# A four-layer graph network on one core: products, additions and target squares in another order

### Which function is being tuned?

```python
def L0(x, src, dst, ea):                 # W1, b1, W2, b2, gamma, beta
    msg = relu(x[src] + ea)
    h = x + segment_sum(msg, dst)
    h = x + relu(h @ W1 + b1) @ W2 + b2
    return (h - h.mean(0)) * rsqrt(h.var(0) + 1e-5) * gamma + beta
def L1(x):    # relu(sum over edges and self loops of norm * (x @ W.T + b)[row])
def L2(x):    # the mean of x over each segment of nodes, given back to each node
def L3(x):    # graph convolution to 128 columns, then @ W_lin + b_lin
x = layernorm(x + L0(x)); x = layernorm(x + L1(x))
x = layernorm(x + L2(x)); x = layernorm(x + L3(x))   # x: 10000 x 512, float32
```

### What does the change do?

In the first layer TensorE takes three of a group's four first products ahead of the sums over edges, where it had one; VectorE makes the targets apart from the additions, does most additions first, and adds the squares behind the totals; ScalarE's order follows. At its end ScalarE takes a square root and VectorE a reciprocal where GpSimd took a power; TensorE spreads the columns without diagonal matrices, and ScalarE copies `cB`. In the second layer's product stage the weights are loaded behind two tiles, and their low parts are made later in VectorE's order. In the stage after it GpSimd clears the first buffers only and VectorE the others. In the last stage ScalarE makes the targets of the first kind, as a square and a relu, where VectorE compared, and the lags are changed.

```diff
--- before.py
+++ after.py
                     pipe(pool, [(gather, 0, 0), (gather, 0, 1)], NQ, 2)
-                    pool.wait_ge(bn_var, 1)
-                    nc.gpsimd.tensor_tensor(col[:, 3, :], col[:, 1, :], power_of[:, 1:2].to_broadcast([P, DC]),
-                                            ALU.pow).then_inc(bn_pow, 1)
...
+
+                    def hotA(q, v, r, u):
+                        t = Q * q + u
                         wait(dve, agg_done, t + 1 - Q)
                         V.tensor_scalar(ohA[:, u, :], iota[:], dlA[:, bass.ds(t, 1)], None, ALU.is_equal)
...
+
+                    def hotB(q, v, r, h):
                         wait(dve, agg_done, Q * q + 2 * h + 2 - Q)
                         V.tensor_tensor(ohB[:, h, :, :], iota_pair, rest_keys(q * 2 + h), ALU.is_equal)
...
-                    pipe(dve, [(with_x, 1, 0), (low_g, 2, 0), (addA, 0, 0), (with_x, 1, 1), (lowA, 0, 0),
-                               (low_g, 2, 1), (addB, 0, 0), (addA, 0, 1), (low_g, 2, 2), (lowB, 0, 0),
-                               (lowA, 0, 1), (with_x, 1, 2), (low_g, 2, 3), (with_x, 1, 3),
-                               (low_h, 1, 0), (addA, 0, 2), (low_h, 1, 1), (residual, 2, 0), (lowA, 0, 2),
-                               (total, 2, 0), (addB, 0, 1), (total_of_squares, 2, 0), (low_h, 1, 2), (residual, 2, 1),
-                               (lowB, 0, 1), (total, 2, 1), (addA, 0, 3), (total_of_squares, 2, 1), (low_h, 1, 3),
-                               (residual, 2, 2), (lowA, 0, 3), (total, 2, 2), (residual, 2, 3), (total, 2, 3),
-                               (total_of_squares, 2, 2), (total_of_squares, 2, 3)], NQ, 2)
+                    pipe(dve, [(addA, 0, 0), (addB, 0, 0), (low_g, 2, 0), (addA, 0, 1), (low_g, 2, 1),
+                               (addA, 0, 2), (with_x, 1, 0), (low_g, 2, 2), (hotA, 0, 0), (lowA, 0, 0),
+                               (with_x, 1, 1), (low_g, 2, 3), (with_x, 1, 2), (with_x, 1, 3), (hotB, 0, 0),
+                               (low_h, 1, 0), (hotA, 0, 1), (lowA, 0, 1), (low_h, 1, 1), (lowB, 0, 0),
+                               (residual, 2, 0), (total, 2, 0), (hotA, 0, 2), (lowA, 0, 2), (addB, 0, 1),
+                               (low_h, 1, 2), (residual, 2, 1), (total, 2, 1), (total_of_squares, 2, 0),
+                               (hotB, 0, 1), (lowB, 0, 1), (addA, 0, 3), (low_h, 1, 3), (total_of_squares, 2, 1),
+                               (residual, 2, 2), (total, 2, 2), (hotA, 0, 3), (lowA, 0, 3), (residual, 2, 3),
+                               (total, 2, 3), (total_of_squares, 2, 2), (total_of_squares, 2, 3)], NQ, 2)
...
                     step(V.tensor_scalar(mean, psA[0][:, 0:DC], 1.0 / N, None, ALU.mult))
-                    step(V.tensor_scalar(var, psA[0][:, DC:2 * DC], 1.0 / N, EPS, ALU.mult, ALU.add))
+                    step(V.tensor_scalar(var, psA[0][:, DC:2 * DC], 1.0 / N, None, ALU.mult))
                     step(V.tensor_tensor(tmp_, mean, mean, ALU.mult))
                     V.tensor_tensor(var, var, tmp_, ALU.subtract).then_inc(bn_var, 1)
 
                     step(V.tensor_tensor(mean, mean, b2, ALU.add))
                     step(V.tensor_tensor(c_, b2, mean, ALU.subtract))
                     dve.wait_ge(bn_pow, 1)
-                    step(V.tensor_tensor(a_, pow_, gamma, ALU.mult))
+                    step(V.reciprocal(tmp_, pow_))
+                    step(V.tensor_tensor(a_, tmp_, gamma, ALU.mult))
                     step(V.tensor_tensor(c_, c_, a_, ALU.mult))
-                    step(V.tensor_tensor(c_, c_, beta, ALU.add))
-
-                    for i in range(2):
-                        for c in range(DC):
-                            last_one = V.tensor_scalar(sq[:, i, c * P:(c + 1) * P], ident[:], col[:, 4 + i, c:c + 1],
-                                                       None, ALU.mult)
-                    last_one.then_inc(bn_diag, 1)
+                    V.tensor_tensor(c_, c_, beta, ALU.add).then_inc(bn_diag, 1)
                     dve.wait_ge(bn_rows, 1)
                     V.tensor_copy(aB[:], psT[0][:, :])
-                    V.tensor_copy(cB[:], psT[1][:, :])
...
-                    pipe(act, [(relus, 2, 0), (highA, 0, 0), (relus, 2, 1), (highB, 0, 0), (relus, 2, 2),
-                               (highA, 0, 1), (relus, 2, 3), (high_h, 1, 0), (high_h, 1, 1), (highA, 0, 2),
-                               (squares, 2, 0), (highB, 0, 1), (high_h, 1, 2), (squares, 2, 1), (high_h, 1, 3),
+                    pipe(act, [(relus, 2, 0), (relus, 2, 1), (relus, 2, 2), (highA, 0, 0), (relus, 2, 3),
+                               (highA, 0, 1), (highB, 0, 0), (high_h, 1, 0), (high_h, 1, 1), (highA, 0, 2),
+                               (squares, 2, 0), (high_h, 1, 2), (squares, 2, 1), (highB, 0, 1), (high_h, 1, 3),
                                (highA, 0, 3), (squares, 2, 2), (squares, 2, 3)], NQ, 2)
+                    act.wait_ge(bn_var, 1)
+                    nc.scalar.activation(col[:, 3, :], col[:, 1, :], ACT.Sqrt, bias=power_of[:, 0:1]).then_inc(bn_pow, 1)
+                    act.wait_ge(bn_rows, 2)
+                    nc.scalar.activation(cB[:], psT[1][:, :], ACT.Copy)
...
-                    pipe(pe, [(first, 2, 0), (sums, 1, 0), (first, 2, 1), (sums, 1, 1), (first, 2, 2), (first, 2, 3),
-                              (sums, 1, 2), (sums, 1, 3), (turn, 1, 0), (turn, 1, 1), (second, 2, 0), (turn, 1, 2),
+                    pipe(pe, [(first, 2, 0), (first, 2, 1), (first, 2, 2), (sums, 1, 0), (first, 2, 3),
+                              (sums, 1, 1), (sums, 1, 2), (sums, 1, 3), (turn, 1, 0), (turn, 1, 1), (second, 2, 0), (turn, 1, 2),
                               (second, 2, 1), (turn, 1, 3), (second, 2, 2), (second, 2, 3)], NQ, 2)
...
                     pe.wait_ge(bn_diag, 1)
                     for i in range(2):
-                        last_one = mm(psT[i][:, :], ones[:], sq[:, i, :], start=True, stop=True)
-                    last_one.then_inc(bn_rows, 1)
+                        for c in range(DC):
+                            last_one = mm(psT[i][:, c * P:(c + 1) * P], col[:, 4 + i, c:c + 1].to_broadcast([P, P]),
+                                          ident[:], start=True, stop=True)
+                        last_one.then_inc(bn_rows, 1)
...
                 def _(sp):
-                    sp.dma_start(w_stage, wt.rearrange("(c p) n -> p c n", p=P)).then_inc(w_ld[0], 16)
-                    sp.dma_start(bB, b.to_broadcast([P, D])).then_inc(w_ld[1], 16)
-
                     def load_d(t, u, r):
+                        if isinstance(t, int) and t == 2:
+                            sp.dma_start(w_stage, wt.rearrange("(c p) n -> p c n", p=P)).then_inc(w_ld[0], 16)
+                            sp.dma_start(bB, b.to_broadcast([P, D])).then_inc(w_ld[1], 16)
                         wait(sp, da_in, t + 1 - Q)
                         if not isinstance(t, int):
                             sp.wait_ge(w_lo, 2)
...
                     V.tensor_scalar(pick[:], pick[:], two[:, 1:2], None, ALU.add).then_inc(pick_in, 1)
-                    dve.wait_ge(w_hi, 1)
-                    V.tensor_tensor(wp[:, 1, :, :], w_stage, wp[:, 0, :, :], ALU.subtract).then_inc(w_lo, 1)
-                    dve.wait_ge(w_hi, 2)
-                    low_half = slice(P // 2, P)
-                    V.tensor_tensor(bp[low_half, :], X[low_half, NT - DC - 1, :], bp[low_half, :], ALU.subtract).then_inc(w_lo, 1)
                     dve.wait_ge(pick_in, 4)
+
+                    def low_parts(t, u, r):
+                        if not (isinstance(t, int) and t == 0):
+                            return
+                        dve.wait_ge(w_hi, 2)
+                        V.tensor_tensor(wp[:, 1, :, :], w_stage, wp[:, 0, :, :], ALU.subtract).then_inc(w_lo, 1)
+                        low_half = slice(P // 2, P)
+                        V.tensor_tensor(bp[low_half, :], X[low_half, NT - DC - 1, :], bp[low_half, :], ALU.subtract
+                                        ).then_inc(w_lo, 1)
...
-                    pipe(dve, [(shift, 3), (offsets, 5), (aggregate, 4), (sum_, 3), (low, 7), (statistics, 3)], NT, U)
+                    pipe(dve, [(shift, 3), (offsets, 5), (aggregate, 4), (sum_, 3), (low, 7), (statistics, 3), (low_parts, 6)], NT, U)
...
                     tp.on_gpsimd(pool)
-                    pool.memset(gA[:], 0.0).then_inc(clear, 1)
-                    pool.memset(gB[:], 0.0).then_inc(clear, 1)
+                    pool.nop().then_inc(pass_done, 1)
+                    pool.memset(gA[:, 0:2, :], 0.0).then_inc(clear, 1)
+                    pool.memset(gB[:, 0:1, :], 0.0).then_inc(clear, 1)
                     pool.wait_ge(clear, 2)
...
                         wait(pool, agg_done, t + 2 - G)
+                        if isinstance(t, int) and t in (2, Q):
+                            pool.wait_ge(clear_rest, t)
                         wait(pool, idx_in, r * (G // Q) + u // Q + 1)
...
```

(38 more changed lines are left out.)

### Where does the old version spend its time?

The page is one execution under the profiler, slowest core; times in us unless marked ns, Lnnn a source line. Parts: engine busy times, 40 slices in busy tenths (PEclk is TensorE's granted clock), DMA queues, the critical chain, the costliest instruction groups (busy, mean ns, idle before and its releaser), DMA issues. The chain is left out here.

```text
span 1765.6 us, 32831 instructions
## 1 busy us (share of the span) xinstructions
PE 1530.1 (87%) x6701; PEld 1066.0 (60%) x6701; DVE 1452.7 (82%) x3233; ACT 907.0 (51%) x1732; POOL 937.8 (53%) x1077
## 2 busy tenths in 40 slices
PE   4731599999999999938999996999998999969996
PEld 2311488888888888726877874333334777745443
DVE  8875698888888888559999992899996888848887
ACT  5931345445454544315666764688872333314545
POOL 4614775554455540025655653766623777767662
PEclk9965799999999999968999998999998999989999
DMA  1004365545445442126766772755631111125554
GB/s 44 0 6 136 105 192 153 170 137 158 142 146 169 140 142 71 48 102 198 233 219 218 229 224 101 213 191 191 192 114 47 50 50 49 50 58 169 172 170 161
DMA packets 152321, 236.45 MB, mean 134 GB/s; under 512 B 30372, under 2 KB 61716, under 8 KB 152273
## 3 DMA queue, kind: packets, MB, share of 16 engines
q1 hardware_dynamic: 119568, 169.01, 30.1%
q0 software_dynamic: 32704, 66.92, 13.1%
HBM read 203.24 MB, written 68.20 MB: 154 GB/s over the span
## 5 line engine op out<-in xcount | busy, mean ns | idle before, releaser
L1042 PE MATMUL psU<-w2p,gT 128*128 128x512 f32 x960 | 239.5, 402 | 2.2 <-DVE gT L889 2.2
L1032 PE MATMUL psG<-hT,w1p 128*128 128x512 f32 x960 | 234.7, 397 | 5.4 <-DVE hT L884 5.4
L1315 PE MATMUL n_psU<-wt_parts,n_xT 128*128 128x512 f32 x960 | 234.9, 393 | 0.0
L1032 PEld LDWEIGHTS psG<-hT,w1p 128*128 128x128 f32 x960 | 181.5, 189 | 49.2 <-issue 5.8
L1315 PEld LDWEIGHTS n_psU<-wt_parts,n_xT 128*128 128x128 f32 x960 | 181.4, 189 | 38.2
L1042 PEld LDWEIGHTS psU<-w2p,gT 128*128 128x128 f32 x960 | 176.9, 189 | 41.5 <-DVE gT L889 2.7
L784 POOL DMA_INDIRECT gA<-in_x,slotidx x80 | 93.8, 1173 | 170.8 <-issue 158.9
L1195 POOL TENSOR_TENSOR X<-X,aB 128x512 f32 (+1 forms) x80 | 114.9, 1442 | 30.9 <-DMA X<-d_dram 30.7
L991 ACT ACTIVATE sq<-ds,real 128x512 f32<-128x512 f32 x80 | 58.0, 725 | 125.3 <-DVE ds L897 125.3
L1388 POOL DMA_INDIRECT n_gA<-table,n_idx x80 | 86.6, 1083 | 57.1 <-issue 54.8
L1657 ACT ACTIVATE n_xT<-n_psT 128x512 f32<-128x512 f32 x80 | 47.8, 597 | 115.3 <-PE n_psT L1682 115.3
(11 more groups left out here) (330 smaller groups left out, 3940.0 us busy)
## 6 DMA issues: line engine op xcount, KB each, us to landing
xs<-in_x SPq DMA_DIRECT2D x80, 256.0 KB, 3.8
d_dram<-ds SPq DMA_DIRECT2D x80, 256.0 KB, 3.2
X<-d_dram SPq DMA_DIRECT2D x80, 256.0 KB, 3.5
n_x<-in_x SPq DMA_DIRECT2D x80, 256.0 KB, 3.0
table<-n_h SPq DMA_DIRECT2D x80, 256.0 KB, 3.2
n_y<-table SPq DMA_DIRECT2D x80, 256.0 KB, 2.9
out_x<-n_xo SPq DMA_DIRECT2D x80, 256.0 KB, 2.1
n_rid<-rid_dram SPq DMA_DIRECT2D x80, 64.0 KB, 2.9
```

Source lines behind the costliest of these rows:

```text
L1032: last_one = mm(psG[m % 2][:, :], w1p[:, i, c, f], hT[:, j, c, :], start=c + i + j == 0, stop=c + i == DC)
L1042: last_one = mm(psU[u % 2][:, :], gT[:, i, c, f], w2p[:, j, c, :], start=c + i + j == 0, stop=c + i == DC)
L1315: last_one = mm(psU[u % 2][:, :], xT[:, u % 2, i, f], wp[:, j, c, :], start=False, stop=c + i == DC)
```

### How fast was the old version?

| what | value |
|---|---|
| profiled execution | 1767.39 us |
| its span | 1765.6 us |
| first layer, steady part | 1.00 of the clock granted to TensorE |
| TensorE busy over the span | 1530.1 us, 87% |
| VectorE | 1452.7 us, 82% |
| ScalarE | 907.0 us, 51% |
| GpSimd | 937.8 us, 53% |

### Faster or slower?

The edit saved 0.63% of the run time.

The changed kernel takes 1756.85 us (median of four runs, 1753.77 to 1759.56) beside 1768.59 us for the kernel before: a ratio of 0.9937, with a 95% interval of 0.9908 to 0.9966. The profiled execution has a span of 1752.0 us, for 1765.6 before. It is faster, by 11.7 us where 26 were forecast; the two profiled executions lie 13.6 us apart.

What follows compares the result with a forecast made beforehand. The prediction took TensorE to bound the first layer's steady part and expected gains elsewhere: 3 + 6 + 4 + 13 = 26 us off 1767, so 1741 us, in a range of 1722 to 1757.

Steps and rivals of the forecast that it cites:

- Nothing, give or take 5 us: First layer, steady part: TensorE is busy all 360 us and keeps every matmul, so VectorE's new order changes nothing, within 5 us.
- 13 us from the last stage: Last stage: targets moved from VectorE to ScalarE, about 0.16 of 0.32 us a tile remaining as gain, over 80 tiles 13 us.
- 3 us at the end of the first layer: End of first layer: diagonal products leave VectorE (1.66 us), second row copy on ScalarE, square root for power; about 3 us saved.
- 4 at the third stage: Third stage's start: GpSimd clears only a quarter of gA before its first gather, VectorE the rest; 4 us saved with gB.
- 6 us at the start of the second layer: Second layer's start: tiles go first, the weights' load and split on VectorE behind them; an estimated 6 us saved.
- The way named for a slower outcome: First layer: TensorE runs dry 1.2 us in each of 20 groups, last stage gains nothing; 1778 us, chance of slower 0.04.

### Why the prediction had the direction right and the size wrong

The main cause of the measured gain is the last stage. With its part of the change alone the kernel took 1749.94 us, for 1766.47 before, and the stage 188.2 for 203.5 us. In this stage TensorE waited for VectorE's targets, and the new kernel waits less: 3.5 us of 120 ahead of a tile's first sum, for 8.9. The main cause of the miss is the first layer: with its three orders put back the changed kernel took 1744.74 us instead of 1756.85, and the layer ended 10.3 us earlier.

- **"Nothing, give or take 5 us" from the first layer, since TensorE is busy there all the time and keeps every matmul: wrong, and this is the step that failed.** It cost 9.9 us: 4.6 at the start, and 5.3 from the first product to the end, where a group of four tiles took 28.07 us instead of 27.75. The work was the same; the time at which VectorE empties an accumulator was not. TensorE sums over edges into two accumulators by turns, so the third and fourth sums of a group need the first two emptied. VectorE's queue runs in order, and the new order put the first emptying behind the next group's third addition, which at the start waits for a gather, and the second behind a part of `g` that waits for TensorE and ScalarE. With TensorE's order put back and only these two steps moved up the kernel took 1742.95 us and a group 27.75 us again, and the first product started at 205.65 instead of 209.37 us, with the additions still early and the squares still late. Even so the layer's column sums start at 764.06 us, for 763.39 before the change: the rest of VectorE's and ScalarE's new orders gained nothing there.
- **The share of each order.** In the changed kernel TensorE's own order also produced the gap: three sums stood in a row, and VectorE stood idle and began the emptying at 421.63 us, just after the second sum was done, 0.84 us ahead of the start of the fourth. Putting TensorE's order back alone left groups at 28.02 us and gave 1.2 us, since VectorE's order then held the same accumulator back. So VectorE's order by itself is enough, by that run. That TensorE's order by itself would be too is read from the changed kernel's trace; VectorE's early emptying under TensorE's new order was not tried.
- **A busy row was read as a bound that nothing can move.** TensorE's 360.00 us of 360 became 359.47, while it did 1645 matmuls instead of 1662. The profile models where a matmul ends: rows of 0.39 us overlap where matmuls follow at 0.23 us, and almost fill a distance of 0.42 too, so the busy time hid the gaps. The start of each group shows them. The Trainium skill, Perfetto Trace Analysis, "Matmuls", says that independent groups should rotate through different PSUM banks (here the accumulators) so that the emptying of one overlaps the next. This trace agrees as far as it goes: the sums do rotate, but with two accumulators and one emptying late the rotation still stalls, 0.42 us between matmuls that otherwise follow at 0.23.
- **13 us from the last stage: the size was right, in part by luck.** The stage shortened by 14.2 us in the changed kernel, by 15.3 alone. That taking the targets off VectorE would cut TensorE's wait came out. The forecast let half of the targets' 0.32 us a tile remain as a gain, on the ground that ScalarE nearly fills, and no row led to the half. ScalarE did not fill: 90.31 us busy of 120, while 102 had been forecast for a stretch with fewer tiles. The sum of 0.8 us a tile overstates it, since neighbouring operations overlap: ScalarE's five groups in the stretch add up to 111.6 us. What holds the stage at its new length was not tested.
- **3 us at the end of the first layer and 4 at the third stage: right.** 2.9 and 3.6 us by the two traces. At the first, 1.7 us came from the diagonal matrices; the square root took 0.30 us where the power took 1.05, but the reciprocal behind it took back 0.18.
- **6 us at the start of the second layer: wrong, a smaller miss than the first layer's; 0.6 us to its first product.** The forecast counted the weights' split as off the path. It stayed on it: VectorE still did the subtraction, 2.27 us at 804.16, ahead of the first tile's low part, which the first product needs. The weights' transfer, now ahead of the second tile's input, made VectorE wait 2.83 us for that tile, after 4.30 us for the first. With the weights first again the first product came 27.24 us into the stage, for 26.70. Over the whole stage the two traces differ by 1.4 us, but with the weights first again it took 308.0 us and the changed kernel 311.5, so that the 1.4 come from the order is not shown.
- **The way named for a slower outcome was the right place, with another cause.** TensorE was to run dry for 1.2 us a group because VectorE puts additions ahead of the first low part of `g`, and the last stage was to gain nothing. TensorE did wait on VectorE's new order, for 0.3 us a group, but for the emptied accumulator: with the additions still ahead of that low part a group took 27.75 us. The last stage did gain.

### What carries over to other kernels?

When two engines run fixed orders around two accumulators, first place the steps that empty them, directly behind the sums that fill them and ahead of anything that waits for a transfer or for a third engine; then move the rest around. A change of order on a fully busy engine is judged by the distance between the starts of successive groups, at the fill and in the steady part, and not by its busy time. A step that is moved "later" is off the path only if nothing that the first result needs stands behind it in the same queue.

### What did the hardware show that was not expected?

In the second layer's product stage VectorE and GpSimd were both slower while both worked. With the weights loaded first the subtraction of 64x512 elements took 1.64 us beside GpSimd's multiplications, and in the changed kernel, with GpSimd idle, 0.69 us. GpSimd's own multiplications took 2.03 us each beside VectorE (four in 8.13 us) and 1.24 us without it (two in 2.48). No run was made to test this by itself. The rows of the changed kernel's timeline:

```profile
786.01 2.48 POOL L1198 TENSOR_TENSOR X<-X,aB 128x512 f32<-128x512 f32 x2 [113.30 <-DMA X<-d_dram]
...
806.47 0.69 DVE L1230 TENSOR_TENSOR bp<-X,bp 64x512 fp32r<-64x512 f32 x1
```

The Trainium skill, SBUF — State Buffer, "Who interferes with whom", says that a VectorE instruction with two SBUF inputs contends with a GpSimd instruction that reads SBUF; these durations agree.
